# A graph layer on one core: the edge stage and the node stage run as one software pipeline instead of two

## The edit

The two stages become one pipeline of 98 turns and a tail. Turn t works on edge chunks t to t - 3 and on node chunks t - 7 to t - 10; on TensorE the node chunk is eight (or nine) behind the chunk that the edge steps have. The order of the steps in a turn is new on ScalarE, VectorE and TensorE. The node steps get SBUF tiles of their own (`sum_T`, `agg_hi`, `agg_lo`, `ewindow_lo`, `epick`). The PSUM banks `src_ps`, `hi_ps`, `lo_ps` and `hid_ps` are used once by an edge step and once by a node step in each turn, `msg_ps` now also takes the transposed maxima, and the transposed sums alternate between two banks instead of four. `normalise` and `pick_columns` are each cut in two steps. The node window is read while the edge stage still runs, so its load waits for the stores of the message rows up to two chunks ahead, and one more check on the lists sends inputs whose nodes drift too far from their edges to the general path. GpSimd's unrolled loop has the gathers of chunk t and the window rest of chunk t - 9. The cut diff:

```diff
     STEP_AT_MOST = (264, 364)
-    CHECKS = CH + 7 * GRID + 7
+    CHECKS = CH + 7 * GRID + 8
+    AHEAD = 2
+    assert CH + WIN <= (AHEAD + 1) * CH
     DE = D + 4
...
     SLOTS = 4
-    JOINT = 6
-    FIRST_ROWS = 12
-    assert STEP_AT_LEAST[-1] == CH and (2 * SLOTS - 1) * 160 * Q + WIN <= FIRST_ROWS * CH
...
         x_T = sb("x_T", [P, SLOTS, CH], F32)
-        sum_T = max_T
+        sum_T = sb("sum_T", [P, 2, CH], F32)
         t_sum_row = sb("t_sum_row", [P, D], F32)
-        agg_hi, agg_lo = src_hi, src_lo
+        agg_hi, agg_lo = sb("agg_hi", [P, 2, CH], F32R), sb("agg_lo", [P, 2, CH], F32R)
+        ewindow_lo = sb("ewindow_lo", [P, 2, 5, D], F32R)
+        epick = sb("epick", [P, 2, PICKS], F32R)
         out_rows = sb("out_rows", [P, SLOTS, Q, D], F32)
...
         row_ps, lo_ps, small_ps, spare_ps = ps("row_ps"), ps("lo_ps"), ps("small_ps"), ps("spare_ps")
-        sum_banks = (msg_ps, row_ps, small_ps, spare_ps)
+        sum_banks = (small_ps, row_ps)
...
-        def turn(stages, t, turn_slot, tail):
-            for lag, step in stages:
-                c = t - lag
-                if isinstance(t, int) and not 0 <= c < NC:
-                    continue
-                step(c, (turn_slot - lag) % SLOTS, tail if isinstance(c, int) and c == NC - 1 else P)
-        def turns(eng, stages, first, end, tail, at):
+        def pipeline(eng, stages, at):
...
             rest = head + (NC - SLOTS - head) // SLOTS * SLOTS
-            for t in range(first, head):
-                turn(stages, t, t % SLOTS, tail)
+            def turn(t, turn_slot):
+                for lag, step in stages:
+                    c = t - lag
+                    if isinstance(t, int) and not 0 <= c < NC:
+                        continue
+                    step(c, (turn_slot - lag) % SLOTS, TAILP if isinstance(c, int) and c == NC - 1 else P)
+            for t in range(head):
+                if t in at:
+                    at[t]()
+                turn(t, t % SLOTS)
             with eng.Fori(head, rest - SLOTS + 1, SLOTS) as t:
                 for k in range(SLOTS):
-                    turn(stages, t + k, k, tail)
-            for t in range(rest, end):
-                if t in at:
-                    at[t]()
-                turn(stages, t, t % SLOTS, tail)
-        def pipelines(eng, edge_stages, node_stages, at):
-            turns(eng, edge_stages, 0, NC, P, at)
-            for i in range(JOINT):
-                if NC + i in at:
-                    at[NC + i]()
-                turn(edge_stages, NC + i, (NC + i) % SLOTS, P)
-                turn(node_stages, i, i % SLOTS, TAILP)
-            turns(eng, node_stages, JOINT, NC + max(lag for lag, _ in node_stages), TAILP, {})
-        def pipeline(eng, stages, tail):
-            turns(eng, stages, 0, NC + max(lag for lag, _ in stages), tail, {})
+                    turn(t + k, k)
+            for t in range(rest, NC + depth):
+                turn(t, t % SLOTS)
...
             def windowed():
-                for c in range(SLOTS, NC):
-                    pool.wait_ge(s_turned, c - SLOTS + 1)
-                    gather(c)
-                    if c == 4 * SLOTS:
-                        pool.wait_ge(s_found_idx, 1)
-                        pool.wait_ge(s_dst_rows, 16)
-                        pool.indirect_dma_start(out=found[:, :], out_offset=None, in_=dst_rows[:, :],
-                                                in_offset=bass.IndirectOffsetOnAxis(ap=row_i[:, 0:1].bitcast(U32), axis=0)).then_inc(s_found, 16)
-                def ewindow_rest(c, slot, parts):
+                pool.wait_ge(s_found_idx, 1)
+                pool.wait_ge(s_dst_rows, 16)
+                pool.indirect_dma_start(out=found[:, :], out_offset=None, in_=dst_rows[:, :],
+                                        in_offset=bass.IndirectOffsetOnAxis(ap=row_i[:, 0:1].bitcast(U32), axis=0)).then_inc(s_found, 16)
+                def ewindow_rest(c, slot):
+                    two = slot % 2
+                    pool.nop(nofuse=True)
                     pool.wait_ge(s_ehi, c + 1)
...
                     pool.wait_ge(s_epick, c + 1)
+                    if later(c, 2):
+                        pool.nop(nofuse=True)
+                        pool.wait_ge(s_epicked, c - 1)
                     pool.nop(nofuse=True)
-                    pool.wait_ge(s_epicked, c - 1) if later(c, 2) else pool.wait_ge(s_picked, NC)
-                    pool.nop(nofuse=True)
-                    pool.tensor_tensor(window_lo[:, slot % 2, :, :], ewindow[:, slot, :, 0:D],
-                                       window_hi[:, slot, :, :].bitcast(F32), ALU.subtract).then_inc(s_elo, 1)
-                pipeline(pool, [(1, ewindow_rest)], tail=TAILP)
+                    pool.tensor_tensor(ewindow_lo[:, two, :, :], ewindow[:, slot, :, 0:D],
+                                       window_hi[:, 2 + two, :, :].bitcast(F32), ALU.subtract).then_inc(s_elo, 1)
+                for t in range(SLOTS, NC + 9):
+                    if t < NC:
+                        pool.wait_ge(s_turned, t - SLOTS + 1)
+                        gather(t)
+                    if t >= 9:
+                        ewindow_rest(t - 9, (t - 9) % SLOTS)
...
-                def load_first_messages():
-                    sp.wait_ge(s_beyond, 16)
-                    for two in range(2):
-                        sp.wait_ge(s_rows_out[two], 16 * FIRST_ROWS // 2)
-                    sp.wait_ge(s_ebase, 1)
-                    for c in range(SLOTS):
-                        load_rows(c, c)
                 def load_messages(c, slot, parts):
-                    if not later(c, SLOTS):
-                        return
-                    if isinstance(c, int) and c == 2 * SLOTS:
-                        for two in range(2):
-                            sp.wait_ge(s_rows_out[two], 16 * (NC // 2))
-                    sp.wait_ge(s_elo, c - SLOTS + 1)
-                    sp.wait_ge(s_enode, c - SLOTS + 1)
-                    load_rows(c, slot)
-                def load_rows(c, slot):
+                    if not later(c, 1):
+                        sp.wait_ge(s_beyond, 16)
+                        sp.wait_ge(s_ebase, 1)
+                    for ahead in (AHEAD - 1, AHEAD):
+                        needed = min(c + ahead, NC - 2 + (slot + ahead) % 2) if isinstance(c, int) else c + ahead
+                        sp.wait_ge(s_rows_out[(slot + ahead) % 2], landed(needed, slot + ahead, 2))
+                        sp.nop(nofuse=True)
+                    if later(c, SLOTS):
+                        sp.wait_ge(s_elo, c - SLOTS + 1)
+                        sp.wait_ge(s_enode, c - SLOTS + 1)
                     first = sp.value_load(bases[0:1, bass.ds(c + NC, 1)], min_val=0, max_val=ROWS - WIN)
...
-                pipelines(sp, [(0, load), (1, load_weights), (2, load_restarts)],
-                          [(0, load_messages), (1, load_x_columns), (8, store_out)], at={NC: load_first_messages})
+                pipeline(sp, [(0, load), (9, load_messages), (9, load_x_columns), (2, load_weights), (3, load_restarts), (14, store_out)], at={})
                 for k in range(SLOTS):
...
                     act.wait_ge(s_ewindow_in[slot], landed(c, slot, SLOTS))
-                    if later(c, SLOTS):
-                        act.wait_ge(s_epicked, c - SLOTS + 1)
-                    elif not later(c, 2):
-                        act.wait_ge(s_picked, NC)
-                    act.activation(window_hi[:, slot, :, :], ewindow[:, slot, :, 0:D], ACT.Copy).then_inc(s_ehi, 1)
+                    if later(c, 2):
+                        act.wait_ge(s_epicked, c - 1)
+                    act.activation(window_hi[:, 2 + slot % 2, :, :], ewindow[:, slot, :, 0:D], ACT.Copy).then_inc(s_ehi, 1)
...
-                def normalise(c, slot, parts):
+                def normalise(c, slot, parts, quarters):
+                    for q in quarters:
+                        last = act.activation(out_rows[0:parts, slot, q, :], sum_banks[slot % 2][0:parts, q * D:(q + 1) * D], ACT.Identity,
+                                              bias=shift[0:parts, slot, q:q + 1], scale=rstd[0:parts, slot, q:q + 1])
+                    return last
+                def normalise_first(c, slot, parts):
                     act.wait_ge(s_rstd, c + 1)
...
                         act.wait_ge(s_out[slot], landed(c - SLOTS, slot, SLOTS))
-                    for q in range(Q):
-                        last = act.activation(out_rows[0:parts, slot, q, :], sum_banks[slot][0:parts, q * D:(q + 1) * D], ACT.Identity,
-                                              bias=shift[0:parts, slot, q:q + 1], scale=rstd[0:parts, slot, q:q + 1])
-                    last.then_inc(s_normal, 1)
-                pipelines(act, [(4, messages), (1, src_columns), (2, hidden), (0, split_window), (1, dst_columns), (5, message_rows), (6, store)],
```

(71 more changed lines are left out.)

## The program it belongs to

```python
def _L0_gnn_ref(h, w, src, dst, W1, b1, W2, b2, U1, c1, U2, c2):
    n = h.shape[0]
    msg_in = jnp.concatenate([h[src], h[dst], w[:, None]], axis=1)
    msg = jax.nn.relu(msg_in @ W1 + b1) @ W2 + b2
    agg = jax.ops.segment_max(msg, dst, num_segments=n)
    deg = jax.ops.segment_sum(jnp.ones((dst.shape[0],), jnp.int32), dst, num_segments=n)
    agg = jnp.where((deg > 0)[:, None], agg, jnp.zeros((), h.dtype))
    upd_in = jnp.concatenate([h, agg], axis=1)
    return jax.nn.relu(upd_in @ U1 + c1) @ U2 + c2
x = _layernorm(x + _L0_gnn_ref(x, edge_weight, src, dst, ...), axis=-1)
```

## Where the time went without the edit

| | before |
|---|---|
| time, median of 3 runs | 959.93 us (952.36 to 962.77) |
| time of the profiled execution | 956.42 us |
| its span | 954.5 us |
| TensorE matmul busy | 907.3 us (95%) |
| VectorE busy | 842.7 us (88%) |
| ScalarE busy | 769.5 us (81%) |
| GpSimd busy | 542.9 us (57%) |
| HBM traffic | 199 MB, 209 GB/s |

### One profiled run, no edit

The page is one execution under the profiler, slowest core; times in us unless marked ns, Lnnn a source line. Parts: engine busy times, 40 slices in busy tenths (PEclk is TensorE's granted clock), DMA queues, the critical chain, the costliest instruction groups (busy, mean ns, idle before and its releaser), DMA issues.

```text
span 954.5 us, 22238 instructions
## 1 busy us (share of the span) xinstructions
PE 907.3 (95%) x4808; PEld 703.6 (74%) x4808; DVE 842.7 (88%) x2698; ACT 769.5 (81%) x1577; POOL 542.9 (57%) x503
## 2 busy tenths in 40 slices
PE   0999999999999899999999899999999999999995
PEld 0788877777777787787777677777777777777774
DVE  7899899999999799999997888888888888888885
ACT  2578787777778677787777699999999999999997
POOL 7777777777777777777773333333333333333331
PEclk9999999999999999999999999999999999999999
DMA  8678878888878688878877477777777777777772
GB/s 256 160 220 228 222 223 232 218 224 221 228 213 227 194 229 230 224 214 232 230 213 209 142 200 206 199 210 204 201 207 207 200 203 211 199 205 208 204 202 96
DMA packets 216660, 199.30 MB, mean 209 GB/s; under 512 B 19134, under 2 KB 171898, under 8 KB 216628
## 3 DMA queue, kind: packets, MB, share of 16 engines
q1 hardware_dynamic: 187878, 145.03, 55.8%
q0 software_dynamic: 12624, 25.92, 12.0%
q10 hardware_dynamic: 16126, 28.01, 7.8%
HBM read 145.21 MB, written 53.67 MB: 208 GB/s over the span
## 4 chain that ended last, share of the span: by engine, by line
PE 52%; POOL 28%; issue 10%; DMA 6%; DVE 2%; ACT 1%; ACTq 0%; DVEq 0%
POOL src_rows L295 28%; PE src_ps L944 9%; PE hid_ps L936 9%; PE lo_ps L928 7%; PE hi_ps L928 6%; PE hid_ps L880 4%; DMA msg_rows<-max_rows 4%; PE hid_ps L882 3%; PE hid_ps L881 3%; DMA src_rows<-in_x_dram,src_idx 2%; PE lo_ps L874 1%; PE hi_ps L874 1%; PE small_ps L955 1%; PE msg_ps L955 1%; PE spare_ps L955 1%
## 5 line engine op out<-in xcount | busy, mean ns | idle before, releaser
L295 POOL DMA_INDIRECT src_rows<-in_x_dram,src_idx x392 | 387.5, 989 | 121.1 <-issue 117.7
L321 POOL TENSOR_TENSOR window_lo<-ewindow,window_hi 128x640 fp32r<-128x640 f32 x98 | 152.7, 1558 | 270.7 <-DVE pick L752 268.6
L703 DVE TENSOR_SCALAR pick<-place,win_row 128x284 fp32r<-128x284 f16 (+4 forms) x490 | 149.6, 370 | 4.5 <-issue 4.5
L874 PE MATMUL hi_ps<-pick,window_hi 128*128 128x284 f32 (+4 forms) x490 | 131.3, 287 | 9.4 <-DVE window_lo L707 9.1
L752 DVE TENSOR_SCALAR pick<-count,ewin_node 128x264 fp32r<-128x264 f16 (+4 forms) x490 | 139.3, 352 | 0.6 <-PE lo_ps L928 0.4
L718 DVE TENSOR_TENSOR_SCAN max_T<-restart,max_T,spare_ps 128x512 f32<-128x512 bf16 x97 | 123.6, 1274 | 14.8 <-ACT spare_ps L537 13.3
L531 ACT ACTIVATE hid_hi<-hid_ps 128x512 fp32r<-128x512 f32 x98 | 58.7, 599 | 93.1 <-PE hid_ps L882 92.9
L928 PE MATMUL hi_ps<-pick,window_hi 128*128 128x264 f32 (+4 forms) x490 | 128.7, 284 | 1.6 <-issue 1.6
L874 PE MATMUL lo_ps<-pick,window_lo 128*128 128x284 f32 (+4 forms) x490 | 128.7, 298 | 0.0
L928 PE MATMUL lo_ps<-pick,window_lo 128*128 128x264 f32 (+4 forms) x490 | 127.9, 294 | 0.0
L944 PE MATMUL src_ps<-hid_T,u 128*128 128x512 f32 x196 | 105.8, 621 | 1.7 <-DVE max_T L759 1.0
(11 more groups left out here) (133 smaller groups left out, 2110.3 us busy)
## 6 DMA issues: line engine op xcount, KB each, us to landing
ewindow<-msg_rows SPq DMA_DIRECT2D x98, 330.0 KB, 3.8
window<-in_x_dram SPq DMA_DIRECT2D x98, 320.0 KB
msg_rows<-max_rows ACTq DMA_DIRECT2D x98, 264.0 KB
x_T<-in_x_cols_dram SPq DMA_DIRECT2D x98, 256.0 KB, 3.2
out_dram<-out_rows SPq DMA_DIRECT2D x97, 256.0 KB, 3.3
place<-place_rows SPq DMA_DIRECT2D x98, 128.0 KB
restart<-restart_rows SPq DMA_DIRECT2D x98, 128.0 KB
src_rows<-in_x_dram,src_idx POOLq DMA_INDIRECT x392
```

Source lines behind the costliest of these rows:

```text
L295: pool.indirect_dma_start(out=src_rows[:, slot, q, :], out_offset=None, in_=x[:, :], in_offset=bass.IndirectOffsetOnAxis(ap=src_idx[:, c, ...
L321: pool.tensor_tensor(window_lo[:, slot % 2, :, :], ewindow[:, slot, :, 0:D], window_hi[:, slot, :, :].bitcast(F32), ALU.subtract).then_inc ...
L703: last = dve.tensor_scalar(pick[:, two, at], place[:, slot, first:end], win_row[:, tile:tile + 1], None, ALU.is_equal)
L874: last = pe.matmul(bank[:, first:end], part[:, two, tile, :], pick[:, two, at], start=(tile == 0), stop=(tile == 4))
```

## A guess before measuring

TensorE was taken to bound both stages: 960 us less 9.5 us of gather waits and 4.4 us at the stages' join gives 946 us; about 5 us for bank handshakes makes 951 us, range 936 to 982 us.

## On the chip

The edit cost 1.5% of the run time.

The joint loop is slower: 972.44 us, median of four runs (970.92 to 974.04), against 959.03 us (952.36 to 962.77) before, here the median of four runs, one more than in the table above. The ratio is 1.0153, 95% interval 1.0111 to 1.0194. The profiled execution has a span of 972.1 us against 954.5 us, 17.6 us more.

A forecast was written before the change was run, and what follows sets the result against it.

The forecast's parts named there:

- this 5 us: Five PSUM banks filled and emptied twice a turn: fills waiting for ScalarE or VectorE evacuations cost about 5 us of gain.
- the strongest way to the other side: Bank handshakes stall TensorE 0.3 us in each of 98 turns: 29 us lost, 975 us; slower by over 1% had 0.30.
- 14 us of gain: TensorE idle time regained: 9.5 us of source-row gather waits plus 4.4 us where the first stage drains into the second.
- VectorE with a tenth of its time free: In a joint turn VectorE wants 8.4 us against TensorE's 9.3 us, below it by only a tenth.
- 9.5 us of gather waits: TensorE's waits for source-row gathers, to be hidden by one gather in 9.3 us rather than in 5.1 us.
- 3.9 us of busy time alone: GpSimd's share of an edge chunk, 3.9 us, within the 5.4 us it was to want in a joint turn.
- 9.3 us of TensorE: What a joint turn wants of TensorE: 5.1 us for an edge chunk and 4.2 us for a node chunk.
- the 23 us of start and 9 us of drain: Time before the first chunk, 23 us, and the drain at the end, 9 us: both stay.
- a gain of 4.4 us at the join of the stages: TensorE's idle time where the first stage drains into the second, 4.4 us, which the joint loop can give back.

## Looking back

### Why the prediction was wrong

**The main cause: the hand-over of one PSUM bank.** The prediction said that TensorE would bound the joint turn, and that banks filled twice a turn would cost about 5 us in all. The step that failed is this 5 us: the mechanism was right and its size was off by more than five times. With update_1 put in a bank of its own the kernel took 945.5 us instead of 972.4 us, and a joint turn 9.05 us instead of 9.35 us: the hand-over of `hid_ps` alone (layer_1 fills it, ScalarE and VectorE empty it, update_1 fills it again) cost 0.30 us a turn, 28 us in 91 turns. With only the messages moved to SBUF, and update_1 left in `hid_ps`, the kernel took 972.5 us, so the memory of the messages has no part in it. The case named as the strongest way to the other side, 0.3 us of stall a turn and 975 us, is what happened as to the stall. That its total also came within 3 us is partly luck: it counted 14 us of gain and no loss at the ends, where 23 us were gained and 13 us lost. The prediction gave no working for its 5 us; what it had set down were busy shares, VectorE with a tenth of its time free. The free share says nothing of this: from the end of layer_1 to the end of the two copies is a chain of latencies (0.60 + 0.69 us and the gaps between engines, 1.36 us), and against it stood 1.41 us of transposes. The bank came free only as they ended, too late to load the next weights under them. The two copies took 0.60 and 0.69 us in the kernel before too, so from these and the new order it could have been estimated that nothing was to spare.

**What the change could win was under-sized.** The prediction said that TensorE bounds both stages and took 9.5 us of gather waits from the list of TensorE's idle time. In the edge stage it was GpSimd's gathers that set the pace: 5.14 us a chunk with the gaps between them, where the prediction counted 3.9 us of busy time alone. So a joint turn did not want 9.3 us of TensorE either; it took 9.05 us once the hand-over was gone. With a quarter of the gathers left out the kernel before took 940.0 us instead of 955.9 us on the same chip, so some 16 us were there. The joint loop did win them: TensorE waits for no gather in its turns, and with a bank of its own for update_1 it is 1.2% faster than the kernel before (945.5 against 955.9 us).

**The ends were taken as unchanged.** The prediction kept the 23 us of start and 9 us of drain and counted a gain of 4.4 us at the join of the stages. Outside the 91 joint turns the changed kernel takes 121.1 us and the one before, for the same chunks, 107.9 us: 13.2 us lost, hardly less (120.2 us) with update_1's own bank. Most of it arises at the front: from the first layer_1 to the seventh it is 41.5 us, where six mean edge intervals of the kernel before take 30.4 us (the first two, 7.3 and 6.0 us, no run explains; the sixth follows below). At the end gains and losses nearly cancel: the last six node intervals take 34.7 instead of 25.4 us, but from the last layer_1 to the node work that follows it is 3.4 instead of 8.9 us (the join of the stages, which the prediction had at 4.4 us), and from the last update_1 to the end of the span 11.7 instead of 13.7 us. The last six node chunks are worked off alone. There the steps that used to cover each other's latency are missing, and a node chunk takes 5.46 us (steady turns) instead of 4.20 us in the stage of its own. update_2 stands right behind update_1 of the same chunk:

```profile
945.35 0.40 PE L877 MATMUL hid_ps<-agg_lo,u1b_hi 128*128 128x512 f32 x1
946.68 1.13 PE L945 MATMUL src_ps<-hid_T,u 128*128 128x512 f32 x2 [0.94 <-ACT hid_T L551]
```

At the front the node steps need rows that edge steps have just stored. VectorE and ScalarE, in their fixed order, wait for that load and hold up the edge steps behind it (waits of 58 to 72 us, then the busy times of 60 to 72 us):

```profile
PE msg_ps L906 <- DVE max_T L709: 3.9, 1, 3.9
ACT window_hi L538 <- DMA ewindow<-msg_rows: 3.8, 1, 3.8
DVE ewin_node L735 <- DMA ewindow<-msg_rows: 3.6, 1, 3.6
```

```profile
60.00:72.00 12.00, 8.10 (x36) 6.76 (x35) 8.59 (x20) 5.32 (x10) 7.27 (x7) 0.72 0.75 220
```

The interval from the sixth layer_1 to the seventh took 12.92 us. The three ahead of it took 5.06 to 5.11 us, and the only node step of TensorE in it, pick_ends, takes 1.35 us in a joint turn: 6.5 us are lost. TensorE stood idle for 3.9 us of it. Behind this wait the granted clock was 0.50 from 64 to 68 us, the lower level of 1.2 GHz, where the stretch from 45 to 60 us had 1.00; the matmuls from the end of the wait to the next layer_1 (64.67 to 71.26 us) took 6.6 us, and the same ones take 4.1 us in turns at the full clock. So some 3.9 us are the wait and some 2.5 us the clock, an estimate from these rows; no run was made on the ends, and their part is read from the traces alone.

**The sum.** By spans: a turn of 9.05 us without the hand-over instead of 9.30 us gave back 23 us in 91 turns, the hand-over took 28 us and the ends 13 us: 17.6 us slower in the profiled executions, 13 us in the medians. Of the 23 us about 16 are the gathers; the other 7 us no run separates (3 of them are as much as the node stage's mean interval of 4.23 us lay above its median of 4.20 us).

**The reading that misled.** TensorE's matmul busy share was 99.6% in the joint turns, and 100% with a bank of its own for update_1, for a turn shorter by 3%. The Trainium skill, page "Perfetto Trace Analysis", section "Identifying the Most-Contended Engine", says that matmul busy share is no good measure of how near a kernel is to its limit, because matmuls are pipelined, and names the busy share of the weight loads beside the rate of arithmetic. This case agrees: the loads' busy share was 76.9% (307.4 of 400 us) in the joint turns and 78.6% (314.4 of 400 us) with update_1's own bank.

### What to carry to other kernels

When two pipelines are joined in one loop, write for every shared buffer the chain from its last write to its next (the copies that empty it, one after the other, with their gaps) and set against it what the filling engine has to do in between by the new order; a busy share below one on the copying engines does not tell this. A step moved on one engine has to be followed through the order of the engines that serve it: putting layer_1 ahead of pick_ends on TensorE alone made the kernel 15% slower here (1120.0 us against 972.4 us), because ScalarE got to the bank no earlier. And a joined loop has ends with half of its work in them: price those chunks at their own latency (5.46 us a node chunk here, against 4.20 us), not at the rate of the full loop.

### What the runs showed of the hardware

A wait just ahead of a weight load cost more here than the idle time that is listed. In the changed kernel TensorE's matmul row had 1.0 us of idle time ahead of update_1 for hid_lo in the whole span, while freeing update_1 of the wait gave 28 us. The weight loads' row came nearer, with 15.7 us in 73 turns:

```profile
PE hid_ps L936 <- DVE hid_lo L682: 1.0, 2, 0.5
PEld hid_ps L936 <- DVE hid_lo L682: 15.7, 73, 0.7
```

The load of update_1's weights did not start until hid_lo was done (505.28, load at 505.34), and with no wait it started 0.12 us ahead of its matmul, under the transposes (508.69 and 508.81, with a bank of its own). The Trainium skill, page "TensorE: Matmul & The Clock Gate", section "Step-by-step: what each phase is for", says that TensorE pulls weight loads ahead of matmuls in flight; the runs agree where nothing is waited for, and show that this load, behind a wait not yet met, stayed behind it. The two passes of update_1's first matmul then took 1.12 us instead of 1.02 us.
